# Mamba pairs: decay rows by DMA, clamped differences, inter-tile part on TensorE, float32 output projection, x projected two pairs ahead

## The edit

- The cumulative decay rows, negated, are written to DRAM once per sequence. A DMA then loads the two rows of a pair, broadcast to 128 partitions, where two float32r matmuls spread them before (`spread_cum`).
- The mask matmuls (`mask_cum`) go. ScalarE makes the differences with eight Relu activations (`spans`), which clamp them at zero, then one Exp over 1024 columns; the causal mask is in `cb`, multiplied once per sequence.
- The inter-tile part: C is multiplied by the growth factor on GpSimd (`weigh_c`), and TensorE adds C times state into the same PSUM bank as the in-tile part. Two VectorE operations on 384 columns (`off`, `total_y`) go.
- The output projection takes one float32 matmul where three float32r ones stood. The high and low parts of the hidden rows (ScalarE, GpSimd) and of the weights go, and the saved weights are half as large.
- x is projected two pairs ahead instead of one, at the end of a pair's work on TensorE; the output projection follows one pair behind instead of two.

```diff
             return ctx.enter_context(nc.semaphore(name))
 
-        bank = [ctx.enter_context(nc.psum_tensor(f"bank{i}", [P, 512], F32)) for i in range(8)]
+        bank = [ctx.enter_context(nc.psum_tensor(f"bank{i}", [P, 512], F32)) for i in range(3)]
+        both = ctx.enter_context(nc.psum_tensor("both", [P, 1024], F32))
+        bank += [both[:, 0:512], both[:, 512:1024]]
+        bank += [ctx.enter_context(nc.psum_tensor(f"bank{i}", [P, 512], F32)) for i in range(5, 8)]
...
+
+            def cum_save(b):
+                sp.wait_ge(s_cum_ev, b + 1)
+                sp.dma_start(cum_rows[bass.ds(b, 1), :, :].rearrange("b h w -> h (b w)"), neg_cum[0:MH, :]).then_inc(s_cum_saved, 16)
+                sp.wait_ge(s_cum_saved, b * 16 + 16)
+
+            def spread_load(b, n, par):
+
+                if isinstance(n, int) and n < 2:
+                    sp.wait_ge(s_mix_exp, b * NPAIR + n + 1)
+                else:
+                    sp.wait_ge(s_grow_ev, b * NPAIR + n - 1)
+                sp.dma_start(spread[:, par, :], cum_rows[bass.ds(b, 1), bass.ds(n * 2, 2), :].rearrange("b h w -> b (h w)")
+                             .to_broadcast([P, 2 * W])).then_inc(spread_in[par], 16)
...
                     for par in range(2):
                         sp.wait_ge(s_w_used, b * NPAIR + i * 2 + par + 1)
                         pair_fetch(i * 2 + par + 2, par)
+                        spread_load(b, i * 2 + par + 2, par)
                         out_fetch(b, i * 2 + par, par)
...
 
+            def weigh_c(b, n, par):
+                pool.wait_ge(s_grow_ev, b * NPAIR + n + 1)
+                pool.tensor_tensor(c_grow[:, par, :, :], c_grow[:, par, :, :],
+                                   c_t[:, P:W].unsqueeze(1).to_broadcast([P, 2, W - P]), ALU.mult).then_inc(s_c_grow, 1)
...
+                pe.wait_ge(s_cum_t_ready, b + 1)
                 ffn_down(b)
-                mask_cum(b, 0)
+                project_x(b, 1, 1)
 
             def project_x(b, n, par):
                 N = b * NPAIR + n
...
@@ -877,33 +862,35 @@
             def off_block(b, n, par):
                 N = b * NPAIR + n
                 pe.wait_ge(s_carried, (N + 1) * 4)
+                pe.wait_ge(s_c_grow, N + 1)
                 for c in range(1, NT):
-                    ins = mm(bank[2][:, (c - 1) * P:c * P], lhsT=state[:, c - 1, :], rhs=c_t[:, c * P:(c + 1) * P], start=True, stop=True)
+                    for h in range(2):
+                        ins = mm(bank[5][h * HD:(h + 1) * HD, c * P:(c + 1) * P], lhsT=state[:, c - 1, h * HD:(h + 1) * HD],
+                                 rhs=c_grow[:, par, h, (c - 1) * P:c * P], start=False, stop=True, skip_group_check=True)
                 ins.then_inc(s_off_done, 1)
 
             def in_block(b, n, par):
                 N = b * NPAIR + n
                 pe.wait_ge(s_mix_ready, N + 2)
                 pe.wait_ge(s_xdt_ready, N + 2)
-                pe.wait_ge(s_base_done, N + 1)
+                pe.wait_ge(s_hid_ready, N + 1)
                 for c in range(NT):
                     for h in range(2):
                         ins = mm(bank[5][h * HD:(h + 1) * HD, c * P:(c + 1) * P], lhsT=x_dt[:, par, c, h * HD:(h + 1) * HD],
-                                 rhs=mix[:, par, h, c * P:(c + 1) * P], start=True, stop=True)
-                ins.then_inc(s_diag_done, 1)
+                                 rhs=mix[:, par, h, c * P:(c + 1) * P], start=(c == 0), stop=(c == 0), skip_group_check=True)
 
             def project_out(b, n, par, begin, last):
 
 
                 N = b * NPAIR + n
-                pe.wait_ge(s_hid_split, N + 2)
+                pe.wait_ge(s_hid_ready, N + 2)
                 if first(b):
                     pe.wait_ge(s_out_ready, n + 3)
                 else:
                     pe.wait_ge(out_fetched[par], (N - NPAIR - par + 2) * 8)
                 for t in range(NT):
-                    ins = mm3(out_tile((6, 7), t), lambda i: hid_r[:, par, i, t * P:(t + 1) * P], lambda i: wo_r[:, par, i, :],
-                              begin and t % 2 == 0, last, skip_group_check=True)
+                    ins = mm(out_tile((6, 7), t), lhsT=hid[:, t * P:(t + 1) * P], rhs=wo_n[:, par, :],
+                             start=begin and t % 2 == 0, stop=last, skip_group_check=True)
                 ins.then_inc(s_projected, 1)
 
             def first_qk(b):
...
@@ -948,51 +935,45 @@
                 if not last:
                     turn_norm(b * 3 + 3, range(NT), (6, 7)).then_inc(s_ln_turned, 1)
 
-                def pair(n, par, more, before=2):
+                def pair(n, par, more, ahead, before=2):
 
 
                     turn_x(b, n, par)
+                    if before > 0:
+                        off_block(b, n - 1, 1 - par)
                     if not more and not last:
                         pe.wait_ge(s_xdt_ready, (b + 1) * NPAIR + 1)
                         pe.wait_ge(s_taps_done, (b + 1) * (NPAIR + 2))
                         first_qk(b + 1)
                     if more:
-                        project_x(b, n + 1, 1 - par)
                         project_gate(b, n + 1, 1 - par)
-                    if before > 0:
-                        off_block(b, n - 1, 1 - par)
-                    if more:
-                        spread_cum(b, n + 1, 1 - par)
-                    if before > 1:
-                        project_out(b, n - 2, par, isinstance(n, int) and n == 2, False)
-                    if more:
-                        mask_cum(b, n + 1)
                     make_states(b, n, par)
                     in_block(b, n, par)
-
-                pair(0, 0, True, before=0)
-                pair(1, 1, True, before=1)
+                    if before > 0:
+                        project_out(b, n - 1, 1 - par, isinstance(n, int) and n == 1, False)
+                    if ahead:
+                        project_x(b, n + 2, par)
+
+                pair(0, 0, True, True, before=0)
                 if not last:
                     pe.wait_ge(s_ln_xnt, b * 2 + 3)
                     pe.wait_ge(s_xnt_half, b * 2 + 3)
-                pair(2, 0, True)
-                pair(3, 1, True)
-                with pe.Fori(2, NPAIR // 2 - 1) as i:
+                pair(1, 1, True, True, before=1)
+                with pe.Fori(1, NPAIR // 2 - 1) as i:
...
 
-            def conv_tanh(k):
+            def conv_tanh(k, over):
                 act.wait_ge(s_taps_done, k + 1)
-                A(conv_th[:], conv_acc[:], ACT.Tanh).then_inc(s_conv_tanh, 1)
+                A(over[:], conv_acc[:], ACT.Tanh).then_inc(s_conv_tanh, 1)
...
-                def decays(n, par):
+                def spans(n, par):
 
                     N = b * NPAIR + n
-                    act.wait_ge(s_cum_spread, N + 1)
+                    act.wait_ge(spread_in[par], (N - par + 2) * 8)
+                    act.wait_ge(s_mix_exp, N + 1)
                     for h in range(2):
-                        ins = A(grow[h * HD:(h + 1) * HD, par, 0:W - P], bank[3 + h][h * HD:(h + 1) * HD, P:W], ACT.Exp)
-                    ins.then_inc(s_grow_ev, 1)
-
-                def mixes(n, par, h):
-
-                    act.wait_ge((s_cum0_done, s_cum1_done)[h], b * NPAIR + n + 1)
-                    for c in range(NT):
-                        ins = A(bank[3 + h][:, c * P:(c + 1) * P], bank[3 + h][:, c * P:(c + 1) * P], ACT.Exp,
-                                bias=cum_neg[:, c, bass.ds(n * 2 + h, 1)])
-                    ins.then_inc((s_mix_exp0, s_mix_exp1)[h], 1)
-
-                decays(0, 0)
-                mixes(0, 0, 0)
-                mixes(0, 0, 1)
+                        for c in range(NT):
+                            ins = A(span[par][:, h, c * P:(c + 1) * P], spread[:, par, h * W + c * P:h * W + (c + 1) * P], ACT.Relu,
+                                    bias=cum_t[:, c, bass.ds(n * 2 + h, 1)])
+                    ins.then_inc(s_span, 1)
+
+                def growth(n, par):
+
+                    A(c_grow[:, par, :, :], spread[:, par, :].rearrange("p (h w) -> p h w", h=2)[:, :, P:W], ACT.Exp,
+                      scale=-1.0).then_inc(s_grow_ev, 1)
+
+                def mixes(n, par):
+
+                    N = b * NPAIR + n
+                    act.wait_ge(s_span, N + 1)
+                    act.wait_ge(s_mix_ready, N + 1)
+                    A(both[:], span[par].rearrange("p h w -> p (h w)"), ACT.Exp, scale=-1.0).then_inc(s_mix_exp, 1)
+
+                act.wait_ge(s_cum_t_ready, b + 1)
+                spans(0, 0)
+                act.wait_ge(s_ffn_out, b + 1)
+                growth(0, 0)
+                mixes(0, 0)
                 if not last:
                     xn_half(b * 2 + 2, 6)
 
...
                         gate_tanh(b, n + 1, 1 - par)
-                        act.wait_ge(s_off_scaled, N + 1)
-                        decays(n + 1, 1 - par)
                         if not ahead and not last:
                             act.wait_ge(s_w_used, N + 2)
```

(120 more changed lines are left out.)

98 lines of the change are left out of this document (32 added, 66 removed).

## What the kernel has to compute

```python
proj = hidden_states @ in_proj_w          # gate, x, B, C, dt
y = conv_general_dilated(xt, conv_w, ...) # 4 taps, per channel
hbc = silu(y + conv_b)
dt = softplus(dt + dt_bias); dA = dt * (-exp(A_log))
cum = cumsum(dA, within the chunk)
decay = exp(where(i >= j, cum_i - cum_j, -inf))
scores = einsum('bcihn,bcjhn->bcijh', C_c, B_c) * decay * dt_c
Y_diag = einsum('bcijh,bcjhp->bcihp', scores, x_c)
states = einsum('bclh,bclhn,bclhp->bchpn', exp(cum_last - cum) * dt_c, B_c, x_c)
prev_states = scan(new = exp(cum_last) * prev + st)
Y_off = einsum('bclhn,bchpn,bclh->bclhp', C_c, prev_states, exp(cum))
yh = Y_diag + Y_off + D_param * x
hidden = yr * silu(gate)
hidden = hidden * rsqrt(mean(hidden^2) + eps) * norm_w
return hidden @ out_proj_w
```

## The kernel as it stood

| | |
|---|---|
| median of 3 runs | 2163.48 us (2162.31 to 2163.68) |
| the profiled execution | 2163.18 us, span 2161.4 us |
| PE busy | 2005.0 us (93% of the span) |
| DVE busy | 1590.2 us (74%) |
| ACT busy | 1275.5 us (59%) |
| POOL busy | 785.7 us (36%) |
| DMA | 180.19 MB, mean 83 GB/s |
| chain that ended last | PE 48%, issue 27%, ACT 11%, DVE 11%, POOL 2% |

### Its profile

How to read it: one execution, slowest core, us unless ns; L and a number is a source line. 1 busy time by engine, 2 the same in 40 slices (tenths; PEclk the granted TensorE clock), 3 DMA queues, 4 the chain that set the end, 5 groups by cost and what they waited for, 6 DMA issues and landing times.

```text
span 2161.4 us, 43737 instructions
## 1 busy us (share of the span) xinstructions
PE 2005.0 (93%) x12940; PEld 1653.2 (76%) x12940; DVE 1590.2 (74%) x2892; ACT 1275.5 (59%) x3110; POOL 785.7 (36%) x1128
## 2 busy tenths in 40 slices
PE   5999989999899998999989999999999999999997
PEld 4888577777688857777778885777778887677776
DVE  4774589999677458888857745888887773588887
ACT  3562388888555227777745513777774551477775
POOL 2110157777300014556530001556661000155565
PEclk9999999999999999999999999999999999999999
DMA  5330233433322102322223200232332220123321
GB/s 188 124 116 1 83 103 131 131 131 126 107 84 70 38 25 75 96 88 87 92 75 87 78 30 16 88 95 89 87 97 83 83 72 1 40 88 92 95 89 54
DMA packets 100364, 180.19 MB, mean 83 GB/s; under 512 B 8336, under 2 KB 30032, under 8 KB 100176
## 3 DMA queue, kind: packets, MB, share of 16 engines
q1 hardware_dynamic: 100304, 179.40, 26.3%
HBM read 139.52 MB, written 39.85 MB: 83 GB/s over the span
## 4 chain that ended last, share of the span: by engine, by line
PE 48%; issue 27%; ACT 11%; DVE 11%; POOL 2%; ACTq 1%; DVEq 1%; DMA 0%; POOLq 0%
PE bank L648 21%; DVE conv_acc L1334 5%; PE bank L891 4%; ACT conv_acc L1100 4%; PE bank L768 4%; ACT place L1182 4%; PE bank L866 3%; PE bank L874 3%; DVE y_in L1464 3%; PE bank L857 3%; PE bank L748 3%; PE bank L776 2%; ACT bank L1189 1%; PE bank L790 1%; DVE place L1469 1%
## 5 line engine op out<-in xcount | busy, mean ns | idle before, releaser
L648 PE MATMUL bank<-xn_r,w_r 128*128 128x512 f32 x2304 | 587.5, 404 | 19.4 <-issue 9.7
L648 PEld LDWEIGHTS bank<-xn_r,w_r 128*128 128x128 f32 x2304 | 421.2, 191 | 115.0 <-issue 27.2
L1334 DVE SCALAR_TENSOR_TENSOR conv_acc<-bank,conv_sb,conv_acc 128x511 f32<-128x511 f32 (+2 forms) x408 | 304.5, 746 | 97.2 <-ACT conv_acc L1100 79.3
L1189 ACT ACTIVATE bank<-bank,cum_neg 128x128 f32<-128x128 f32 x1024 | 288.1, 361 | 47.3 <-PE bank L857 44.2
L648 PE MATMUL bank<-place_r 128*128 128x512 f32 (+3 forms) x1536 | 284.4, 333 | 9.4 <-DVE place_r L1268 6.8
L648 PEld LDWEIGHTS bank<-place_r 128*128 128x128 f32 x1536 | 236.4, 191 | 27.3 <-DVE place_r L1268 11.7
L541 POOL TENSOR_TENSOR carry<-state,dec 128x128 f32<-128x128 f32 x256 | 105.2, 411 | 407.2 <-ACT state L1024 385.7
L515 POOL TENSOR_TENSOR rstd<-var_eps,minus_half 128x4 f32<-128x4 f32 (+2 forms) x12 | 9.7, 807 | 664.3 <-DVE var_eps L1281 664.3
L1029 ACT ACTIVATE place_r<-bank 128x512 fp32r<-128x512 f32 (+1 forms) x320 | 158.1, 556 | 149.5 <-PE bank L648 121.4
L1268 DVE TENSOR_TENSOR place_r<-bank,place_r 128x512 fp32r<-128x512 f32 (+1 forms) x320 | 186.7, 632 | 78.2 <-ACT place_r L1029 78.2
L1182 ACT ACTIVATE place<-bank 64x384 f32<-64x384 f32 x256 | 124.1, 485 | 164.2 <-DVE y_in L1464 162.7
(11 more groups left out here) (143 smaller groups left out, 3613.2 us busy)
## 6 DMA issues: line engine op xcount, KB each, us to landing
w_r<-pair_split SPq DMA_DIRECT2D x96, 512.0 KB, 4.3
w_r<-qkv_split SPq DMA_DIRECT2D x48, 512.0 KB, 4.0
wo_r<-out_split SPq DMA_DIRECT2D x96, 256.0 KB, 2.6
pair_split<-w_r SPq DMA_DIRECT2D x32, 512.0 KB, 3.4
qkv_split<-w_r SPq DMA_DIRECT2D x16, 768.0 KB, 3.8
w_r<-qkv_split SPq DMA_DIRECT2D x48, 256.0 KB, 3.1
raw<-in_w_pair SPq DMA_DIRECT2D x32, 256.0 KB, 3.5
out_split<-wo_r SPq DMA_DIRECT2D x32, 256.0 KB, 2.0
```

The costliest lines, as they stand in the source:

```text
L648: ins = mm(out, lhsT=w(a), rhs=m(b), start=(start and i == 0), stop=(stop and i == 2), **kw)
L1189: ins = A(bank[3 + h][:, c * P:(c + 1) * P], bank[3 + h][:, c * P:(c + 1) * P], ACT.Exp, bias=cum_neg[:, c, bass.ds(n * 2 + h, 1)])
L1334: stt(out=conv_acc[:, back:W], in0=src[:, 0:W - back], scalar=conv_sb[:, ch, TAPS - 1 - back:TAPS - back], in1=conv_acc[:, back:W], op0=AL ...
```

## A guess before measuring

TensorE was taken to set the pace: 1.52 - 0.6 = 0.9 us less per pair, about 7.85 us. Saving 84 us in three sequences and 9 us in the first made 2070 us, 2038 to 2115 us in 8 cases of 10.

## On the chip

New time over old: 0.9514, so faster.

The kernel after takes 2057.92 us (median of 4 runs, 2056.03 to 2059.48) against 2162.96 us before: ratio 0.9514, 95% interval 0.9497 to 0.953, or 105 us less. The forecast was 2070 us.

The account below looks back on a forecast made before the run.

Parts of the forecast that it names:

- That TensorE sets the pace, with only a gap of 0.53 us: Loop over pairs: TensorE paces the 8.77 us pair, its largest idle gap 0.53 us before the mask matmuls, awaiting growth exponentials.
- What goes from TensorE: spread 0.55 us, mask with its wait 0.97 us: TensorE, each pair: removing the spread and the mask with its wait for growth saves 1.52 us.
- What comes: 0.6 us: TensorE, each pair: output projection +0.1 to 0.3 us, inter-tile product +0.2 us, waiting for x_dt about 0.2 us.
- the 0.1 to 0.3 us that were forecast: Output projection on TensorE: eight passes of 256 float32 columns take at most 1.88 us against 1.59 us.
- against 0.4 us: TensorE, each pair: twelve inter-tile passes instead of six, +0.2 us, and waiting for x_dt before the gate projection, about 0.2 us.
- 84 us were forecast: Loops of three sequences: 31 pairs each save 0.9 us per pair, 84 us.
- In the first sequence only 0.3 us per pair, 9 us, because ScalarE also splits weights: First sequence's loop: ScalarE's weight split adds about 1.1 us per pair, so only 0.3 us saved each, 9 us.
- VectorE loses work, ScalarE keeps about as much, the decay rows come in time: Other engines, each pair: VectorE loses work, ScalarE has about 7.4 us, the decay rows' DMA has a whole pair's time.
- two times 1.11 us were counted: ScalarE, each pair: eight Relu steps come in, at 1.11 us for four like the present exponentials.
- The way to the other side, ScalarE as pacemaker with 9.0 us pairs: Rival: Relu steps and wide exponential between state copy and tanh make ScalarE pacemaker; 9.0 us pairs, kernel 2195 us; slower 0.08.

## Afterwards

### Why the prediction was right in its total and wrong in several of its terms

The main cause of the measured 105 us: a steady pair of Mamba heads takes 8.03 us instead of 8.75 us, since TensorE no longer spreads the decay rows and adds the mask, and no other engine's loop of waits is left above TensorE's own time. The loops over pairs give 92 of the 108 us by which the profiled spans differ. Both halves, the work taken off TensorE and the loop of waits taken apart, are needed. When four matmuls of 512 columns, as many columns as spread and mask had, were put back into the kernel after, the pair lasted 8.93 us and the kernel 2179.9 us, more than before the change. When the mask and the wait for it were left out of the kernel before, which took 0.97 us off TensorE's slots, the pair fell only to 8.55 us and the kernel to 2147.25 us, since a chain through ScalarE's and VectorE's lists then set the pace. The decay rows by DMA and the inter-tile part on TensorE were not tried alone, so what each of them gives is not shown.

Point by point:

- *That TensorE sets the pace, with only a gap of 0.53 us.* True of the kernel after, not of the kernel before. TensorE was busy 93% of the span, but its slots without the gap sum to 8.24 us and the pair took 8.75 us: the chain ran through the projection of x, the convolution, a tap, the scaled inter-tile part, the growth exponentials, the mask and the in-tile part. This step failed. The sum came out near because the change took this loop apart too. Had it only taken work off TensorE, the same sum would have been wrong by most of its size, as the kernel without the mask shows: 0.97 us off TensorE, 0.20 us off the pair.
- *What goes from TensorE: spread 0.55 us, mask with its wait 0.97 us.* Right. Both slots are gone.
- *What comes: 0.6 us.* It was 0.79 us, so a pair lasts 8.03 us and not 7.85 us. The output projection in eight passes of 256 float32 columns has a slot of 1.64 us against 1.59 us: 0.05 us more, below the 0.1 to 0.3 us that were forecast. The inter-tile product with the wait for x_dt (x times dt, made by VectorE) costs 0.48 us more, against 0.4 us. Not counted were 0.12 us at the turn of x and 0.14 us at the two projections, which no longer follow one another. In sequences 2 to 4 the loops saved 62 us where 84 us were forecast. Some 4 us of this lie in the first pair of the second and of the third sequence, which became 2.2 and 1.8 us longer.
- *In the first sequence only 0.3 us per pair, 9 us, because ScalarE also splits weights.* This step failed. The first sequence's loop saved 30.2 us, nearly 1 us per pair, and its pairs last 8.03 us like the others. The estimate summed durations of single operations: 7.4 us for ScalarE in the later sequences, 8.5 us in the first with 1.1 us for the weight split. The same sums come out of the kernel after (7.3 and 8.5 us), but the durations overlap, so ScalarE is busy for less than TensorE's 8.03 us. Dividing its busy time in the loop of the first and of the third sequence by 31 pairs gives 7.6 and 6.8 us. The windows from first to last turn of x of the kernel after (window, length, then busy time and instructions of PE, PEld, DVE, ACT, POOL, granted clock, DMA share, GB/s):

```profile
272.50:521.82 249.32, 241.32 (x1775) 197.00 (x1773) 207.20 (x279) 235.73 (x526) 206.65 (x243) 0.99 0.59 197
1286.00:1535.44 249.44, 241.34 (x1775) 197.01 (x1773) 207.37 (x279) 210.87 (x466) 170.69 (x213) 0.99 0.44 147
```

- *What the first sequence had lost before.* No term was given for it. Every other pair took 9.42 us, with a VectorE addition stretched by GpSimd (below). With nothing but the output projection changed to float32 in the kernel before, these pairs are gone: the loop takes 269.4 us instead of 279.5 us. That run takes high and low parts off ScalarE, VectorE and GpSimd at once, so which of them mattered is not shown.
- *VectorE loses work, ScalarE keeps about as much, the decay rows come in time.* Right: VectorE's busy time fell from 1590.2 to 1449.0 us, ScalarE's rose from 1275.5 to 1302.5 us, and the decay rows landed 3.8 us after their issue (5.8 us at most) with 8.03 us to a pair; DMA has 0% of the chain. The eight Relu steps take 2.44 us together, where two times 1.11 us were counted.
- *That projecting x two pairs ahead is part of one sum over TensorE.* It adds no work there and was given no term. It is worth 69 us: with x projected one pair ahead in the kernel after, and the clamp steps placed to fill ScalarE's wait, the kernel took 2127.28 us, with pairs of 8.35 us, and of 9.27 us in the first sequence. But it is no gain by itself. In the kernel before, the same move, with the inter-tile product moved forward, made pairs of 9.45 us and 2246.06 us: the turn of x, and with it VectorE's products, then come later, and in its chain the growth stands behind them.
- *The way to the other side, ScalarE as pacemaker with 9.0 us pairs.* It did not happen with x projected two pairs ahead, but it is close by: with x one pair ahead and ScalarE's order not changed, pairs took 9.63 us and the kernel 2291.39 us.
- *The time outside the loops.* No term was given, and 15.6 us came from there. The kernel before with only the output projection changed also saved 10.4 us outside the loops, so most of it seems to belong to that part. Between the first and the second loop lie 261.3 us before, 256.4 us with that part alone and 253.1 us after, and the granted clock in the first 30 us of this stretch is 0.83, 0.94 and 0.94. Between the second and the third loop the change gained next to nothing: 261.4, 259.2 and 261.0 us, with 0.83, 0.94 and 0.77. So the clock has a share; how large it is was not tried.

The errors cancel: 22 us too much for sequences 2 to 4, 21 us too little for the first, 15.6 us outside the loops not counted. So it is partly luck that 2070 us is near 2057.92 us.

### What to carry to other kernels

An engine that is busy 93% of the time may still not be what sets the pace: follow the chain through one period of the loop, and sum the busy engine's slots without the gaps. Here the loop of waits (8.75 us) and the engine's own time (8.24 us) lay close together, and parts of the change by themselves brought little or cost time: 16 us for the mask, 24 us for the output projection, 83 us lost by the early projection of x; all together brought 105 us. So price both limits after the change and take the higher. And take an engine's load from busy time in a window, not from a sum of durations of single operations.

### What the runs showed of the hardware

A VectorE operation with two inputs in SBUF waited for a GpSimd operation. In the kernel before, the addition of 384 columns (L1469) takes 0.55 us in sequences 2 to 4, but up to 1.37 us in the first, where GpSimd has the weight split as well and its sum of squares falls on it:

```profile
421.31 1.27 POOL L564 TENSOR_TENSOR sumsq<-sumsq,place 128x512 f32<-128x512 f32 x1
421.63 1.37 DVE L1469 TENSOR_TENSOR place<-place,y_in 128x384 f32<-128x384 f32 x1
```

It ends at 423.00 us, 0.42 us after GpSimd's at 422.58 us. In the next pair it takes 0.84 us and ends at 431.87 us, again 0.42 us after GpSimd's at 431.45 us. The Trainium skill, SBUF — State Buffer, section "SBUF: two separate sides", says that a VectorE operation with two SBUF inputs and a GpSimd operation that reads SBUF exclude one another for the whole instruction; the trace agrees, with 0.82 us added to 0.55 us in the first case and 0.29 us in the second. In the kernel after, this addition is gone, and the two products that follow read one input from PSUM: the gated product at 420.45 us takes 0.69 us while GpSimd is at work.

The granted clock fell after a wait in the first pair of a loop. In the kernel after TensorE waits 2.17 us for x_dt in the first pair of the third sequence, and then (same columns as above):

```profile
1286.00:1289.60 3.60, 1.43 (x10) 1.09 (x9) 3.37 (x5) 3.40 (x10) 0.82 (x2) 1.00 0.53 172
1289.60:1293.00 3.40, 3.40 (x22) 3.00 (x22) 1.89 (x3) 1.92 (x4) 2.28 (x4) 0.57 0.25 50
```

The engine was busy 1.43 of 3.60 us, and the next 3.40 us ran mostly at the lower of its two levels, 1.2 GHz (the granted clock is 0.57 of 2.4 GHz in the mean). That first pair takes 9.11 us against 7.28 us before the change.

Two heads side by side cost the inter-tile product little: twelve passes on 64 columns of weights take 0.88 us where six on 128 took 0.83 us.
